# More filler columns at chunk boundaries and in the first chunk, other slots for its projection pieces, last masks by halves

### What is the reference?

```python
xp = einsum('bld,de->ble', x, Wx)            # x: (2, 512, 128)
for t in range(512):                         # a serial recurrence
    h = tanh(xp[:, t] + h @ Wh)              # h: (2, 128)
expert = argmax(h @ Wr + br)                 # 8 experts, one for each token
g = gelu(h @ W1[expert] + b1[expert], approximate=False)   # 128 -> 384
out = x + g @ W2[expert] + b2[expert]        # 384 -> 128
```

### Which lines change?

`fill_behind` gives more columns: 128 more in slot 0, 31 and in the projection slots of chunk 0, 64 more in slots 1, 3, 4, 5 and 6 and in the second half of chunk 0, and 256 in the slots `S_XP` of the last chunk. The projection pieces of chunk 0 go to slots 19, 23, 27 and 30. In the tail, the second copy of each half of the masks is made right behind the first copy of that half, and a wait of VectorE that another covers is left out.

```diff
-S_XP0, S_XC0 = (19, 22, 25, 28), 30
+S_XP0, S_XC0 = (19, 23, 27, 30), 31
 def fill_behind(c, s):
     if c == 0:
-        return 320 if s in S_XP0 else 576 if s < C // 2 else 640
+        return 448 if s in S_XP0 else 576 if s < C // 2 else 704
     if s < S_MM:
-        return (512, 640, 384, 384, 576, 640, 640)[s]
-    return 0 if s in S_XP else 256
+        return (640, 704, 384, 448, 640, 704, 704)[s]
+    if s == C - 1:
+        return 384
+    return 0 if s in S_XP and c < LAST else 256
...
                         if c == LAST:
-                            if k == 0:
-                                dve.wait_ge(mask_up_ready, 2 * c + 2)
                             dve.wait_ge(g_hi_ready, KB * c + k + 1)
...
                         last.then_inc(mask_made, 1)
-                if c == LAST and s == S_MASK + 2:
-                    for half in range(2):
-                        for e in range(HALF):
-                            own = onehot[:, 0, half * HALF + e:half * HALF + e + 1]
-                            last = nc.tensor.matmul(last_mask_copy(half)[:, e, :], own.to_broadcast([128, 128]),
-                                                    ident16[:, 0:N], start=True, stop=True)
-                        last.then_inc(mask_copy_made, 1)
+                        if c == LAST:
+                            for e in range(HALF):
+                                own = onehot[:, 0, half * HALF + e:half * HALF + e + 1]
+                                last = nc.tensor.matmul(last_mask_copy(half)[:, e, :], own.to_broadcast([128, 128]),
+                                                        ident16[:, 0:N], start=True, stop=True)
+                            last.then_inc(mask_copy_made, 1)
```

### What did one profiled run look like?

The page is one execution under the profiler, slowest core; times in us unless marked ns, Lnnn a source line. Parts: engine busy times, 40 slices in busy tenths (PEclk is TensorE's granted clock), DMA queues, the critical chain, the costliest instruction groups (busy, mean ns, idle before and its releaser), DMA issues.

```text
span 342.0 us, 15223 instructions
## 1 busy us (share of the span) xinstructions
PE 333.4 (97%) x5931; PEld 268.8 (79%) x5931; DVE 170.3 (50%) x1439; ACT 214.3 (63%) x1713; POOL 1.1 (0%) x15
## 2 busy tenths in 40 slices
PE   5999999999999999999999999999999999999997
PEld 4788878788787887888778888887888787887886
DVE  2774544454454535545354454535545454454545
ACT  5985666566666666666566566656656566566652
POOL 1000000000000000000000000000000000000000
PEclk9967999999999999989999898999989999899989
DMA  7600000000000000000000000000000000000000
GB/s 246 234 2 2 4 6 3 4 7 3 6 5 7 2 2 8 4 6 4 2 6 5 7 2 7 3 4 7 2 7 3 4 7 3 6 3 9 2 2 10
DMA packets 4390, 5.55 MB, mean 16 GB/s; under 512 B 2656, under 2 KB 2912, under 8 KB 4320
## 3 DMA queue, kind: packets, MB, share of 16 engines
q1 hardware_dynamic: 4176, 4.53, 4.1%
q10 hardware_dynamic: 144, 0.07, 0.1%
HBM read 4.07 MB, written 0.52 MB: 13 GB/s over the span
## 4 chain that ended last, share of the span: by engine, by line
PE 97%; issue 1%; DMA 1%; ACT 0%; DVE 0%
PE mask L534 20%; PE early L523 20%; PE pre L511 18%; PE z L560 11%; PE y L570 11%; PE early L518 6%; PE pre L506 4%; PE pre L534 4%; PE mask L591 1%; PE z L591 1%; PE z L582 1%; DMA head_x_sb<-in_head_x_dram 1%; PE z L542 1%; PE z L603 0%; PE pre L613 0%
## 5 line engine op out<-in xcount | busy, mean ns | idle before, releaser
L281 ACT ACTIVATE hi<-early 128x2 f16<-128x2 f32 x511 | 91.2, 179 | 117.9 <-PE early L523 114.9
L367 DVE CUSTOM_DVE_ANT_0 lo<-state,hi 128x2 f16<-128x2 f32 x512 | 85.5, 167 | 156.6 <-ACT state L275 130.1
L534 PE MATMUL mask<-Wh_pair,Wh_low 128*128 128x256 f16 (+2 forms) x577 | 131.9, 281 | 0.0
L511 PE MATMUL pre<-hi,Wh_pair 128*128 128x2 f16 x1022 | 97.9, 165 | 0.0
L518 PE MATMUL early<-xp,ident_up 128*128 128x2 f16 x511 | 91.5, 179 | 0.5 <-ACT xp L291 0.5
L523 PE MATMUL early<-head,Wh_pair 128*128 128x2 f16 x510 | 88.8, 174 | 1.9
L511 PE MATMUL pre<-lo,Wh_low 128*128 128x2 f16 x511 | 90.0, 176 | 0.0
L277 ACT ACTIVATE head<-pre 128x2 f16<-128x2 f32 x511 | 87.2, 171 | 0.0
L275 ACT ACTIVATE state<-pre 128x2 f32<-128x2 f32 x512 | 81.0, 158 | 0.7 <-PE pre L615 0.7
L523 PEld LDWEIGHTS early<-head,Wh_pair 128*128 128x128 f16 x510 | 51.2, 100 | 30.8
L518 PEld LDWEIGHTS early<-xp,ident_up 128*128 128x128 bf16 x511 | 51.4, 101 | 26.2 <-issue 2.7
(11 more groups left out here) (84 smaller groups left out, 289.3 us busy)
## 6 DMA issues: line engine op xcount, KB each, us to landing
W_sb<-in_W_dram SPq DMA_DIRECT2D x3, 512.0 KB, 6.3
W_sb<-in_W_dram SPq DMA_DIRECT2D x6, 256.0 KB, 7.4
out_dram<-y_sb SPq DMA_DIRECT2D x16, 32.0 KB, 1.5
x_sb<-in_xT_dram SPq DMA_DIRECT2D x1, 480.0 KB, 7.8
b_sb<-in_bias_dram SPq DMA_DIRECT2D x1, 256.0 KB, 7.9
head_x_sb<-in_head_x_dram SPq DMA_DIRECT2D x1, 96.0 KB, 2.4
head_h_sb<-in_head_h_dram ACTq DMA_DIRECT2D x1, 65.0 KB, 2.5
small_sb<-in_small_dram SPq DMA_DIRECT2D x1, 8.0 KB, 7.7
```

The costliest lines, as they stand in the source:

```text
L281: nc.scalar.activation(columns(hi, q, s), early[:, 0, :], ACT.Tanh, scale=1 / PRE).then_inc(e_ready, 1)
L367: return nc.vector.tensor_tensor_reduce(out=out, in0=v, in1=v_hi, scale=UP, scalar=0.0, op0=ALU.subtract, op1=ALU.max, accum_out=extreme[: ...
L511: return nc.tensor.matmul(columns(pre, q, s), weights, state_part, start=False, stop=True, skip_group_check=True)
L534: nc.tensor.matmul(bank[:, 2 * N:2 * N + n], Wh_low[:, :], stream[:, 0:n], start=True, stop=True)
```

### What were the times without the change?

| | |
|---|---|
| median of 3 runs (lowest, highest) | 343.55 us (342.95, 345.67) |
| profiled execution, its span | 344.12 us, 342.0 us |
| TensorE busy, ScalarE busy, VectorE busy | 333.4, 214.3, 170.3 us |
| mean granted TensorE clock | 0.955 of full speed |
| first and last tanh into `state` (line 275), 511 steps apart | 4.47 us, 332.09 us |
| two of them 21 steps apart, all at full clock | 154.25 us, 167.64 us |
| windows of 1 us with a clock below 0.9 after 30 us | from 149, 190, 211, 252, 293 and 323 us, each over within 4 us |

### What did the forecast say?

The prediction took the ring of the recurrence to bound the kernel, TensorE at half clock. It summed 343.55 - 1.5 (clock) + 0.6 (slot 0) - 0.15 (tail) to 342.5 us, range 341.3 to 344.2.

### Faster or slower?

About level: a run takes 0.33% less time than it did.

| | before | after |
|---|---|---|
| median of 17 runs each (lowest, highest) | 343.89 us (342.95, 345.67) | 342.90 us (342.48, 343.10) |
| ratio after to before, 95% interval | | 0.9967 [0.9956, 0.9977] |
| profiled execution, its span | 344.12, 342.0 us | 342.48, 340.4 us |
| mean granted clock of the profiled execution | 0.955 | 1.000 |
| ring, first to last tanh into `state` | 327.62 us | 325.99 us |

The change saves 0.99 us, 0.33%. Every one of the 17 runs after shows a mean clock of 1.0, and the spread between the runs shrinks from 2.7 to 0.6 us. The profiled execution after, 342.48 us, is the fastest of its 17, so the two traces lie 1.64 us apart and not 0.99 us.

The account below looks back on a forecast made before the run.

Parts of the forecast that it names:

- The ring of the recurrence bounds the kernel: All steps: the ring sets 0.638 us per step at full clock; TensorE has room in most slots, so filler there is free.
- At half clock TensorE sets the step: Steps at half clock: TensorE itself sets 0.66 us per step, more in projection slots and slot 0.
- Nearly all falls go: Chunk 0 and chunk boundaries: columns added where the clock fell remove nearly all falls, giving back 1.5 us.
- All six later falls lie behind chunk boundaries: After chunk 0's fall, from near 19.8 to 29.5 us: the clock falls six times more, about 3 us each, behind chunk boundaries.
- The clock gives back 1.5 us: Whole recurrence: low stretches and their wide slots cost about 1.7 us (327.62 against 326.0); 1.5 us of it comes back.
- Slot 0 has no room: Slot 0, only some 0.01 us to spare: 128 more columns cost about 0.04 us per boundary, 15 times, 0.6 us.
- The tail gives back 0.15 us: Tail: TensorE idles 0.19 us for the masked low part; an earlier mask copy gives back some 0.15 us.
- What follows the last result: End of the kernel: the forecast sum has no term for it.
- The strongest way to the other side: Some 40 low slots: clock still falls, 64 to 128 more columns cost 0.05 to 0.11 us each; with slot 0, about 346.5 us.

### Why was the prediction right, and which of its terms were off?

The prediction was 342.5 us, a gain of 1.05 us on 343.55 us; the gain was 0.99 us, from 343.89 us by more runs to 342.90 us, a ratio of 0.9967 [0.9956, 0.9977]. The main cause is TensorE's granted clock. Before, it fell to half (1.2 GHz) near 20 us in the first chunk, behind five later chunk boundaries and once inside the last chunk; the mean clock was 0.955. With the added columns it is 1.0 in all 17 runs. Between a quarter and somewhat over a half of what this is worth, by the trace or by the times, is given back by 128 columns in slot 0, the first step of a chunk, where TensorE has no room.

- **The ring of the recurrence bounds the kernel, and most slots have free room for filler at full clock: right.** A clean chunk took 20.37 us before, and 20.37 us too in the changed kernel with slot 0 put back to 512 columns, although slots 1, 3 to 6 and 31 held 64 to 128 more columns.
- **At half clock TensorE sets the step, 0.66 us, and more in slot 0 and the projection slots: right.** Before, ordinary steps in a fall took 0.67 us instead of 0.63 to 0.64, the two projection slots inside the fall of the first chunk 0.85 us each, and slot 0 of the next chunk, still in that fall, 0.91 us.
- **Nearly all falls go: right, and through both places.** With the first chunk's part alone the first two chunks took 20.72 and 20.39 us instead of 21.19 and 20.82, but the clock still fell three times later, and the kernel took 343.40 against 344.06 us. With the columns of the later chunks alone the clock fell only in the first chunk of the profiled execution, and the kernel took 343.77 us. With the projection pieces of chunk 0 moved but no columns added, the fall there came later and stayed, and the kernel took 343.97 us: the columns are needed, spacing alone does not do it.
- **All six later falls lie behind chunk boundaries: wrong for one.** The sixth, from 323.5 us, lies inside the last chunk, whose projection slots had neither a projection nor filler. It went with the change, which puts 256 columns there. Those were run only together with the boundary slots. The fall of the first chunk was read as over by 29.5 us; a mean clock of 0.52 from 29 to 30 us puts its end at 30.0 us.
- **The clock gives back 1.5 us: too small.** The changed kernel with slot 0 at 512 columns, free of falls but in one run, took 341.84 against 344.06 us, a ratio of 0.9938: 2.2 us, of which the tail is 0.19, so the clock is worth about 2.0 us. The ring says the same: it gained 2.19 us (327.62 to 325.43), not the 1.7 us that were taken as the whole cost of the falls. The term was sized by a clean step of 0.638 us, from 21 steps that held all eight of the longer steps of their chunk (0.64 us, at its projection slots). Without falls the mean step is 0.637 us, and over 511 steps such a difference, with its rounding, is 0.6 us.
- **Slot 0 has no room, and its 128 columns cost 0.04 us per boundary, 0.6 us in all: right in kind, somewhat small.** The step behind slot 0 grew from 0.634 to 0.676 us and the one after it by 0.006 us, and the ring grew by 0.56 us in one trace and 0.78 us in another. With 768 columns the step was 0.730 us: at this point each column is on the ring. By the measured times the price is 1.1 to 1.2 us (341.84 against 342.90 and 343.05 us); the rest of it lies behind the last result.
- **The tail gives back 0.15 us: right.** From the last tanh to the last result it took 7.41 us instead of 7.60. It was not run alone, but the four traces with the changed tail read 7.41 to 7.42 us and the four without it 7.60 to 7.61 us.
- **What follows the last result was put at nothing: missed.** It took 2.3 us before, and 2.5 and 3.0 us in two traces of the changed kernel. Its last store landed later; why stays open.
- **The strongest way to the other side** was that the clock still falls and wider slots at 1.2 GHz then cost more, 346.5 us. It did not happen. The later chunks' columns alone give a hint of its mechanism: runs at a mean clock of 0.984 to 0.985 (an estimate from this share and the span of 342 us: some 10 us at half clock) took 344.45 and 344.48 us where those at 1.0 took 342.91 and 342.97 us. That is 1.5 us, where a fall of 10 us in the narrower slots of the kernel before cost the first two chunks 1.0 us (42.01 against 41.03 us in the changed kernel with slot 0 put back). No trace of such a run was kept, so that the wider slots made the difference is not shown.

That the total came so close is in part luck. Take two executions as far apart as the medians, 344.12 us before and 343.12 us after. The ring gained 1.40 us where 0.9 was forecast, the tail gained 0.18 us where 0.15 was forecast, the start gained 0.07 us, and the end lost 0.65 us, and neither of these two was forecast: together 1.00 us. The ring's surplus and the end's loss nearly cancel.

The Trainium skill (TensorE: Matmul & The Clock Gate, Part 1) says that the clock gate has two states, 1.2 and 2.4 GHz, and looks at activity in windows that run on freely and don't start with the kernel. The traces agree on the two states: a window of a microsecond that lies wholly in a fall reads 0.50, one outside 1.00. The kernel with the later chunks' columns alone differs from run to run in its mean clock (0.984 to 1.0) and by 1.6 us in time. Windows that run on freely would fit that, but no run here shows them.

The same page (Why this matters for your kernels) advises against idle gaps between bursts of matmuls, since they bring the slow clock back. Here it fell with no such gap: TensorE was counted 0.98 to 1.00 busy in each microsecond from 8 to 20 us. So the absence of such gaps was not enough here to keep the full clock; the measurement decides.

### What carries over to other kernels?

Read the granted clock in windows of about a microsecond; a busy share of 99% hides a clock at half. When filler is to hold the clock, put it only in slots where the timeline shows TensorE waiting behind its filler for the ring: such slots took 64 to 128 columns without a longer step, while slot 0, where the ring's product followed the filler without a wait, passed on nearly every column. Test each place alone, since a net gain of 1 us was here a gain of 2 us and a loss of 0.6 to 1.2 us.

### What did the runs show that was not expected?

- A fall can last longer when there are fewer, and what it costs depends on the slots that it covers. With the first chunk's part alone there were three of about 7 us instead of six of about 3 us. A short one behind slot 0 covered some five steps of 0.67 us and cost 0.2 us. A long one that began ahead of slot 0 cost 0.75 us in a whole chunk: 0.27 us of it in slot 0 (0.91 instead of 0.63 us) and 0.19 us in the next projection slot (0.83 instead of 0.64 us). So counting falls does not price them.
- The end of the span, behind the last vector operation, varied from 2.3 to 3.0 us between kernels that are the same there, with waits of 1.0 to 1.6 us for the last store. The four traces with 512 columns in slot 0 all have the short end and the four with more a longer one; no run shows why. Differences of a few tenths between kernels are safer read from the ring in the trace than from the total, if the executions compared stand near their medians.
